# Attention sums normed with features on partitions, halves packed by transfers

## What was changed

The values get sixteen columns of ones in place of one, so that each head's product holds 16 features and 16 equal copies of its sum, on 32 partitions. Nothing of them is turned by PE any more. ACT copies the product out of PSUM, eight transfers per half group put features and sums into two packed tiles with the same 64 partitions, and DVE takes the reciprocal of 64x512 sums and multiplies 64x512 features by it, at slots 13 and 26 of the group's 32. The last half group is packed by PE with picking matrices.

The maxima are split into three by POOL, turned by three bf16 matmuls in the ring of score banks, and copied out by ACT as one more use of that ring. So the side uses are maxima and outputs alone; their slots move from before tiles 0 and 2 to tiles 1 and 3 of four, ten maxima of the next-but-one group are made ahead in place of seven.

Before attention: the transposes of the normalised input use two pairs of banks in turn, the search for the threshold has its steps as constants (two operations of DVE less a round), the first head features have two buffers, ACT normalises expert 0's rows.

```diff
-VW = HD + 1
+VW = 2 * HD
-BEFORE_TILE = (0, 2)
+BEFORE_TILE = (1, 3)
-AHEAD = 7
+AHEAD = 10
...
-    seq = [] if last and g == NG - 1 else [("max", n, 1) for n in range(AHEAD, MAXES)] + [("neg",)]
+    seq = [] if last and g == NG - 1 else [("max", n, 1) for n in range(AHEAD, MAXES)]
...
-    extra[22] = ("norm", 0)
     if g == 0 and not first:
-        extra |= {9: ("turn", 0), 13: ("out", 0), 18: ("turn", 1), 26: ("out", 1)}
+        extra |= {8: ("out", 0), 19: ("out", 1)}
...
+def ring_stream(n):
+    return {} if n == B * NG - 1 else {25: ("neg",)}
+
+def scaled_at(n):
+    return ({13: 2 * n - 1} if n else {}) | {26: 2 * n}
...
+            def pack(number):
+                n, half = divmod(number, 2)
+                g = n % NG
+                sp.wait_ge(s["pv_done"], number + 1)
+                if number >= 4:
+                    sp.wait_ge(s["norm_done"], number - 3)
+                for j in range(G4):
+                    row = g % 2 * G4 * HD + j * HD
+                    for place, first_row in ((OT[row:row + HD, g // 2, half * 512:(half + 1) * 512], LO * j), (sums[row:row + HD, half, :], LO * j + HD)):
+                        sp.dma_start(place, pvs[first_row:first_row + HD, half, :]).then_inc(s[f"pack_in{half}"], 16)
...
+            def split_maxima(n, count):
+                pool.wait_ge(s["side_done"], count)
+                if n > 0:
+                    pool.wait_ge(s["exp_done"], 1 if n == 1 else ring_use(n - 2, 25) + 1)
+                m = nmax[:, n % 2, :]
+                chain(nc.gpsimd.tensor_copy(nsplit[:, 0, :], m))
+                chain(nc.gpsimd.tensor_tensor(out=nrest, in0=m, in1=nsplit[:, 0, :], op=ALU.subtract))
+                chain(nc.gpsimd.tensor_copy(nsplit[:, 1, :], nrest))
+                nc.gpsimd.tensor_tensor(out=nsplit[:, 2, :], in0=nrest, in1=nsplit[:, 1, :], op=ALU.subtract).then_inc(s["neg_split"], 1)
...
+            def ring_copy(r):
+                act.wait_ge(s["sc_ready"], r + 1)
+                nc.scalar.activation(nparts, PS[0:3 * MAXES, ring_bank(r), 0:P], ACT.Copy).then_inc(s["exp_done"], 1)
...
-                        o4 = PS[:, bank, :].rearrange("p (t h d) -> p t h d", t=4, h=G4)
-                        chain(nc.vector.reciprocal(rsum[:, half, :, :], o4[:, :, :, HD]))
-                        nc.vector.tensor_tensor(out=dst, in0=o4[:, :, :, 0:HD], in1=rsum[:, half, :, :].unsqueeze(3).broadcast_to([P, 4, G4, HD]),
...
+            def divide(number):
+                n, half = divmod(number, 2)
+                g = n % NG
+                dve.wait_ge(s[f"pack_in{half}"], (n + 1) * 8 * 16)
+                rows = slice(g % 2 * G4 * HD, (g % 2 + 1) * G4 * HD)
+                packed = OT[rows, g // 2, half * 512:(half + 1) * 512]
+                inverse = sums[rows, half, :]
+                nc.vector.reciprocal(inverse, inverse).then_inc(s["inverse_done"], 1)
+                dve.wait_ge(s["inverse_done"], number + 1)
+                nc.vector.tensor_tensor(out=packed, in0=packed, in1=inverse, op=ALU.mult).then_inc(s["norm_done"], 1)
...
+            def ring_turn(r, n):
+                ring_wait(r)
+                pe.wait_ge(s["neg_split"], n + 2)
+                for part in range(3):
+                    ins = mm(PS[MAXES * part:MAXES * (part + 1), ring_bank(r), 0:P], nsplit[:, part, :], ident_b[:, :], start=True, stop=True)
+                ins.then_inc(s["sc_ready"], 1)
...
-                elif u[0] == "norm":
-                    pe.wait_ge(s["pv_done"], 2 * n + 1 if u[1] == 0 else 2 * n)
-                    for t in range(4):
-                        ins = nc.tensor.transpose(PS[:, bank, t * P:(t + 1) * P], pvs[:, u[1], t * P:(t + 1) * P], ident)
-                elif u[0] == "turn":
-                    for kb in range(KB):
-                        for t in range(4):
-                            ins = nc.tensor.transpose(PS[:, bank + kb, t * P:(t + 1) * P], O[:, u[1] * 4 + t, kb * P:(kb + 1) * P], ident)
...
+                elif u[0] == "pick":
                     pe.wait_ge(s["pv_done"], 2 * n + u[1])
+                    for part in range(2):
+                        ins = mm(PS[G4 * HD:P, bank, part * 256:(part + 1) * 256], picks[:, part, :], pvs[:, 1, u[1] * 256:(u[1] + 1) * 256], start=True, stop=True)
```

More of the change, by code:

```diff
@@ L108, in side_stream, with ring_start, ring_number, ring_use @@
 def side_stream(g, first, last):
-    seq = [] if last and g == NG - 1 else [("max", n, 1) for n in range(AHEAD, MAXES)] + [("neg",)]
+    seq = [] if last and g == NG - 1 else [("max", n, 1) for n in range(AHEAD, MAXES)]
     if not (last and g >= NG - 2):
-        seq = seq[:-1] + [("max", 0, 2), ("max", 1, 2)] + seq[-1:] + [("max", n, 2) for n in range(2, AHEAD)]
+        seq += [("max", n, 2) for n in range(AHEAD)]
+    assert len(seq) <= SLOTS
     extra = {}
-    if not (first and g == 0):
-        extra[6] = ("norm", 1)
-    extra[22] = ("norm", 0)
     if g == 0 and not first:
-        extra |= {9: ("turn", 0), 13: ("out", 0), 18: ("turn", 1), 26: ("out", 1)}
+        extra |= {8: ("out", 0), 19: ("out", 1)}
     if last and g == NG - 1:
[L120 to L130, removed]
+        extra |= {27: ("out half", 0), 28: ("out half", 1), 30: ("out early",)}
+    return [([extra[slot]] if slot in extra else []) + seq[slot:slot + 1] for slot in range(SLOTS)]
+def ring_stream(n):
+    return {} if n == B * NG - 1 else {25: ("neg",)}
+def scaled_at(n):
+    return ({13: 2 * n - 1} if n else {}) | {26: 2 * n}
+def ring_start(n):
+    return 1 + sum(TILES + len(ring_stream(m)) for m in range(n))
+def ring_number(n, tile):
+    return ring_start(n) + tile + sum(2 * slot <= tile for slot in ring_stream(n))
+def ring_use(n, slot):
+    return ring_number(n, 2 * slot) - 1
+def ring_bank(r):
+    last = ring_start(B * NG - 1)
+    if r >= last:
+        return (6, 7, *(SCORES[(last + m + 2) % 3] for m in range(3)))[(r - last) % 5]
+    return SCORES[(r + 2) % 3]
 def uses(first, last):
@@ L317, in program, with turn_bank @@
         assert 10 + 2 * (FIRST_THIRD - 1) == NT and BISECT - FIRST_THIRD + 1 == 15
+        def turn_bank(c):
+            return 6 if c in (1, 3) else 0
         def third_bank(k):
             return 4 + k % 2 * 2
[L322 to L327, removed]
+        lead_uses = [("max", n, 2) for n in range(AHEAD)]
         LEAD = MAXES + len(lead_uses)
@@ L361, in program @@
         TAIL = side_base(B - 1) + sum(uses(False, True))
-        tail_uses = [(kind, a) for kind in ("norm late", "turn late", "out late") for a in range(2)]
-        TAIL_BANKS = (6, 7, 0, 1, 4, 5)
+        tail_uses = [(kind, a) for kind in ("pick", "out late") for a in range(2)]
+        TAIL_BANKS = (6, 7, 4, 5)
         @block.sync
@@ L477, in attend_row @@
                         sp.dma_start(out[bass.ds((b - 1) * S, S), :].rearrange("(t p) d -> p t d", p=P), outs).then_inc(s["out_out"], 16)
+                    n = b * NG + g
+                    if n > 0:
+                        pack(2 * n - 1)
                     if g == 2:
                         load_base(b)
+                    if g == 0 and not first:
+                        sp.wait_ge(s["side_done"], side_base(b) + at_use(("out", 0), 0, first, last))
+                    pack(2 * n)
                     if not (last and g == NG - 1):
-                        load_aug((g + 1) % NG, side_base(b) + at_use(("neg",), g, first, last))
+                        load_aug((g + 1) % NG, ring_use(b * NG + g, 25))
                     if not last:
-                        sp.wait_ge(s["sc_ready"], (b * NG + g + 1) * TILES)
+                        sp.wait_ge(s["sc_ready"], ring_start(b * NG + g + 1))
                         load_qk(b + 1, g)
@@ L618, in add_bias, with attend_row @@
                                         op=ALU.add).then_inc(s["accb_done"], 1)
[L620 to L624, removed]
-                        add_bias(b + 1)
-            values_row(0, True)
-            for b in range(1, B):
-                values_row(b, False)
+            def attend_row(b, first, last):
+                for g in range(NG):
+                    n = b * NG + g
+                    if 1 <= n < B * NG - 1:
+                        pool.wait_ge(s["pv_ready"], n * PAIRS_G)
+                        copy_values(*divmod(n + 1, NG))
+                    if g == 2:
+                        add_bias(b + 1)
+                    if n < B * NG - 1:
+                        split_maxima(n + 1, side_base(b) + at_use(("max", MAXES - 1, 1), g, first, last))
+            attend_row(0, True, False)
+            for b in range(1, B - 1):
+                attend_row(b, False, False)
+            attend_row(B - 1, False, True)
         @block.scalar
@@ L746, in head_high, with first_rows @@
                 act.wait_ge(s["h0_done"], n + 1)
-                if n > 0:
-                    act.wait_ge(s["h0_out"], 128)
-                nc.scalar.activation(parts_h0[:, 0, :], rot[:, 0, :], ACT.Copy).then_inc(s["h0_hi"], 1)
```

(100 more changed lines are left out.)

126 lines of the change are left out of this document (54 added, 72 removed).

## What the kernel has to compute

```python
attn = jnp.einsum('bhqd,bhkd->bhqk', query, key) / scale
attn = jax.nn.softmax(attn, axis=-1)
out = jnp.einsum('bhqk,bhkd->bhqd', attn, value)
out = out.transpose(0, 2, 1, 3).reshape(b, s, d_model)
return out @ Wo_w + Wo_b

x = L0_attn_x
xn = _layernorm(x, axis=-1)
x = x + _L0_attn_ref(xn, ...) + _L0_ffn_ref(xn, ...)
```

## Where the time went without the edit

| what | value |
|---|---|
| median of 3 runs | 1159.24 us (1157.92 to 1160.91) |
| the profiled execution | 1158.73 us, span 1156.7 us |
| PE busy | 1115.6 us (96%) |
| DVE busy | 817.9 us (71%) |
| ACT busy | 681.1 us (59%) |
| POOL busy | 191.8 us (17%) |
| granted clock of PE, from 60 us on | 1.00 |
| 676 to 720 us: PE, DVE, ACT busy | 43.26, 38.15, 33.16 of 44 us |
| PE transposes of the norm (L1389) from 480 us on | x112, 18.4 us busy |
| PE transposes of the turn (L1393) from 480 us on | x56, 7.6 us busy |

### Its profile

The page is one execution under the profiler, slowest core; times in us unless marked ns, Lnnn a source line. Parts: engine busy times, 40 slices in busy tenths (PEclk is TensorE's granted clock), DMA queues, the critical chain, the costliest instruction groups (busy, mean ns, idle before and its releaser), DMA issues.

```text
span 1156.7 us, 27142 instructions
## 1 busy us (share of the span) xinstructions
PE 1115.6 (96%) x11816; PEld 520.3 (45%) x11816; DVE 817.9 (71%) x1172; ACT 681.1 (59%) x1258; POOL 191.8 (17%) x146
## 2 busy tenths in 40 slices
PE   7999989999999999999999999999999999999998
PEld 6743456666666533333343333334333334433333
DVE  7489743444333888888887888888788888788802
ACT  4765431111111377777766777776677776577794
POOL 3623833444422200010000010000001000001000
PEclk8999999999999999999999999999999999999999
DMA  7844795778431102323122350330505303011001
GB/s 235 211 141 150 220 224 170 169 169 169 115 96 18 21 3 56 47 48 58 26 33 34 61 93 12 47 58 2 92 3 93 52 7 57 2 39 39 2 3 37
DMA packets 69223, 90.04 MB, mean 78 GB/s; under 512 B 9776, under 2 KB 52272, under 8 KB 69104
## 3 DMA queue, kind: packets, MB, share of 16 engines
q1 hardware_dynamic: 61728, 75.38, 29.3%
q0 software_dynamic: 7376, 12.92, 5.0%
HBM read 58.36 MB, written 29.52 MB: 76 GB/s over the span
## 4 chain that ended last, share of the span: by engine, by line
PE 83%; DVE 8%; DMA 2%; ACT 2%; POOL 2%; SPq 1%; issue 1%; ACTq 0%; DVEq 0%; POOLq 0%
PE PS L1368 36%; PE PS L1497 18%; PE PS L1474 8%; PE PS L1453 8%; DVE marks L1028 5%; PE PS L1256 2%; PE PS L1424 2%; PE PS L1389 2%; POOL arena L517 1%; PE PS L1238 1%; PE PS L1441 1%; DMA qk<-arena 1%; ACT expP L802 1%; PE PS L1159 1%; PE PS L1393 1%
## 5 line engine op out<-in xcount | busy, mean ns | idle before, releaser
L1028 DVE TENSOR_REDUCE marks<-PS 128x1 f32<-128x1024 f32 x512 | 604.5, 1219 | 157.5 <-PE PS L1441 87.9
L802 ACT ACTIVATE expP<-PS 128x512 f32<-128x512 f32 x1024 | 531.8, 604 | 222.0 <-PE PS L1368 221.8
L1368 PE MATMUL PS<-arena 96*32 96x512 bf16 (+1 forms) x4096 | 290.9, 380 | 9.3 <-DVE marks L1028 7.3
L1368 PE MATMUL PS<-qkbuf 99*32 99x512 bf16 (+1 forms) x3784 | 271.4, 380 | 7.1 <-DVE marks L1028 5.5
L1497 PE MATMUL PS<-expP,Vg 128*17 128x512 f32 x2048 | 264.6, 592 | 1.9 <-ACT arena L786 1.1
L1368 PEld LDWEIGHTS PS<-arena 96*32 96x32 bf16 (+1 forms) x4096 | 103.2, 95 | 209.4 <-issue 51.1
L1368 PEld LDWEIGHTS PS<-qkbuf 99*32 99x32 bf16 (+1 forms) x3784 | 94.9, 95 | 184.0 <-ACT expP L802 40.0
L775 ACT ACTIVATE arena<-PS,arena 128x512 f32<-128x512 f32 x64 | 43.8, 687 | 181.5 <-PE PS L1453 181.5
L1453 PE MATMUL PS<-arena,expP 128*128 128x512 f32 x256 | 119.5, 592 | 3.3 <-ACT arena L775 3.0
L1474 PE MATMUL PS<-expP,arena 128*128 128x256 f32 x512 | 114.9, 379 | 0.0
L555 POOL COPY Vg<-V 128x544 f32<-128x544 f32 x16 | 10.8, 714 | 607.0 <-PE PS L1497 607.0
(11 more groups left out here) (187 smaller groups left out, 682.3 us busy)
## 6 DMA issues: line engine op xcount, KB each, us to landing
expP<-fc SPq DMA_DIRECT2D x16, 1024.0 KB, 7.4
qkbuf<-qk SPq DMA_DIRECT2D x96, 128.0 KB, 5.2
arena<-qk SPq DMA_DIRECT2D x96, 128.0 KB, 5.5
qk<-arena SPq DMA_DIRECT2D x14, 384.0 KB, 3.6
qk<-arena SPq DMA_DIRECT2D x14, 336.0 KB, 3.0
qkbuf<-x SPq DMA_DIRECT2D x8, 512.0 KB, 8.2
table<-qkbuf POOLq DMA_DIRECT2D x8, 512.0 KB, 7.5
acc<-expP SPq DMA_DIRECT2D x8, 512.0 KB, 3.1
```

Of the source, the lines that this page charges most:

```text
L802: nc.scalar.activation(expP[:, p % RING * PAIRS_KT + i // G4, i % G4, :], PS[:, score_bank(g, tile, last), :], ACT.Exp, scale=SCALE).then_ ...
L1028: return nc.vector.tensor_reduce(nmax[:, which, n], PS[:, bank:bank + 2, :].rearrange("p b k -> p (b k)"), AX.X, ALU.max, negate=True)
L1368: ins = mm(PS[part, bank, :], rows[:, at + part.start:at + part.stop], moving, start=True, stop=True)
```

## Forecast, written ahead of the run

Attention was taken as PE-bound, with divisions on DVE stopping PE. Ordinary groups +35 us, output groups -4, last group -3, tail +2, earlier edits -6 summed to +24 us: 1183 us, range 1162 to 1202.

## Measured

New time over old: 1.0882, so slower.

The changed kernel takes 1261.34 us (1257.55 to 1262.63, 4 runs) against 1158.58 us for the kernel before, run beside it: a ratio of 1.0882, 95% interval 1.087 to 1.0895. That is 103 us slower. The prediction had the side right and the size wrong: 1183 us, with a range up to 1202.

What follows compares the result with a forecast made beforehand.

Steps and rivals of the forecast that it cites:

- the reciprocal's price: On DVE in attention: 6.75 ns an element, so 512 elements take about 3.5 us; with the product, 4.2 us a division.
- The strongest case for the other side: DVE's 512-element reciprocal takes 0.7 us, a division 1.4 us, PE never stops: about 1085 us; chance of faster 0.11.
- each division stops PE, and nothing makes it up: In attention's steady step, each division on DVE stops PE for some 3.2 us, twice a group, never made up later.
- the about 0.9 us that PE has in hand: PE's reserve in attention's steady step, as it can run only two side uses ahead of DVE.
- a stop was taken to cost its own length: In ordinary attention groups, two divisions' stops add 6.4 us to PE's 42.2 us, with nothing further.
- the twelve ordinary groups: Attention groups without outputs: each goes from 45.67 to 48.6 us, 2.9 us longer; +35 us over twelve.
- the groups with outputs: Three attention groups with output work lose their turns and come out 1 to 2 us shorter each, -4 us.
- The edits ahead of attention: Before attention, the edits take a few short waits away, about -6 us.
- The last group with the tail: End of attention: no maxima to hold up, -3 us; the tail's two reciprocals of 256 add 2 us.
- PE loses work: In ordinary attention groups, PE loses 3.9 us of transposes, turned maxima and waits; the ring's small turn returns perhaps 0.4 us.
- more columns of ones cost PE nothing: In attention's value matmuls, columns of ones beyond the first add no PE time, since 512 queries stream either way.

## Review

### Why the prediction had the side right and the size wrong

**The main cause.** The change divides on DVE by a reciprocal of 64x512 in one piece, twice in each of attention's 16 groups. It takes 3.34 us, and with the 0.69 us product behind it DVE makes no maximum for 4 us. PE, which may run only two maxima ahead, stops behind 28 of the 31 divisions, for 3.3 us on average, 93 us in all. During or right after 22 of these stops its granted clock falls from 1.00 to 0.50 for a few microseconds; in all of attention the clock costs another 53.7 us. With the reciprocal alone made a cheap operation of the same shape the kernel took 1126.3 us (one run) in place of 1261.3; the reciprocal is thus worth 135 us, more than the whole loss of 103 us.

**Right: the reciprocal's price.** The prediction drew 6.75 ns an element from reciprocals of 8 and 16 elements and came to 3.5 us for 512 elements. Measured were 3.344 us for 512, 1.757 us for 256 and 0.938 us for 128 elements, 6.3 ns for each further element. The strongest case for the other side, that this slope would not hold and a long reciprocal would take 0.7 us, did not come about; its price of 1085 us was too low as well, since the kernel with the cheap operation took 1126.3. The Trainium skill, "VectorE: DVE Perf Modes", section "First, the fixed hardware budget", says that the reciprocal repeats a hardware division step eight times. The trace agrees that it costs several times what a product of the same shape costs (3.344 against 0.685 us); it doesn't show the steps.

**Right: each division stops PE, and nothing makes it up.** The forecast was 3.2 us a division, from 4.2 us of DVE less the about 0.9 us that PE has in hand; the trace has 28 such stops of 3.3 us on average. Three of them are 4.7 to 5.6 us long because an addition on POOL lengthened the product, for which the forecast had no term; the other 25 take 2.5 to 4.0 us, 3.1 us on average. Cutting the reciprocal into four pieces, two or three maxima apart, took the longest such wait from 5.6 to 1.5 us and the kernel from 1261.3 to 1189.5 us, with 12 us more of reciprocals on DVE.

**Wrong: a stop was taken to cost its own length.** This is the step that failed. The sum priced a division at the 3.2 us of its stop and nothing behind it; it had no term for the clock, since the trace before showed a granted clock of 1.00 through all of attention; but that kernel's PE never waited there for more than 1.1 us at a time. In the changed kernel PE stands still for 2.67 us from 539.4 us on, and from 544 to 547 us the granted clock is 0.50; eight matmuls that took 1.03 us together take 1.82. Lost are 53.7 us, two thirds of the 78 us by which the forecast fell short; the twelve ordinary groups were to become 35 us longer and became 79.7 us longer, and 43.8 us of that are the clock's. With 2.5 us of matmuls of zeros put ahead of each place where PE waits out a division the kernel took 1209.4 us, 52 us less, though DVE's work and the lateness of PE's useful work stayed. The Trainium skill says of this clock in "TensorE: Matmul & The Clock Gate", section "What's actually happening": "the default state is throttled, and activity releases the throttle." This case's trace agrees, at 0.50 after the stop at 539 us. But six of the 28 stops, among them one of 3.40 us before 467.11 us, were followed by no lower clock, so a stop of this length doesn't always pay, and what decides it stays open.

**Wrong: the groups with outputs.** The three groups that also multiply by the output weights were to lose their turns and come out 4 us shorter in all, stops included. They came out 9.6 us longer, 59.2 us each in place of 56.0. The work taken from them was worth 5.1 us each (50.9 us with the cheap operation), where the forecast needed some 8 us. The divisions cost 8.3 us each, of which 2.5 us are the clock's, where the forecast had 6.4 us.

**Wrong in small ways.** The edits ahead of attention were to save 6 us; the first exponential starts at 397.4 us in place of 393.4, 4 us later, for a reason that was not followed. The last group with the tail was to become 1 us shorter. From the copy of the product ahead of it to the end it took 52.8 us in place of 47.2; with the cheap operation it took 48.5 us. In the changed kernel PE waits there 3.0 us for the last product ahead of the outputs, whose reciprocal waits for transfers that SP issues one after another, sixteen in 21.11 us; 2.4 us are lost by the clock. The two tail reciprocals hold PE for 2.5 us in both.

**Right: PE loses work.** From 395 us on PE's busy time without the clock's part fell by 41.0 us (737.4 to 696.4 us). The forecast took 3.9 us from each of twelve ordinary groups and put 0.4 us back, 42 us in all, in transposes and waits together, and the turns (7.6 us busy before) besides. The ordinary group without the long division came out at 42.9 us, near the 42.2 us of the sum. That more columns of ones cost PE nothing held too: a matmul of the values takes 596 ns on average with 32 columns and the cheap operation, and took 592 ns with 17. With the long division and its product added to the kernel before, and nothing else changed, that kernel took 1273.9 us (one run); the changed kernel's 1261.3 us is only 13 us better, so what the packing saves is small beside what its division costs.

### What to carry to other kernels

Price an operation that moves to another engine in its new shape, and ask how long that engine then answers nobody: here two pairs of banks covered about 1 us, not 4. Then add what a stop of PE does after it ends: look whether the granted clock falls, and count the matmuls behind it at the slow price. Look also for work of PE that needs nothing of DVE: in the kernel before, a division added beside the 3.7 us of output matmuls stopped PE hardly at all (1.2 us more in a group of two divisions, where groups without outputs lost 10.0 us). A long operation in pieces, spread over the group, is the remedy that was tried on the changed kernel; it doesn't help below the engine's sum of work, which here was itself too much (groups of 46.9 us and more with the pieces, 45.7 us before the change).

### What the runs showed of the hardware that was not expected

- A stop of PE of 2.67 us was followed, about 1.9 us after PE was back at work, by about 3.4 us at half the granted clock; at another stop, of 5.62 us, it fell while PE still stood. Of 28 stops of 2.5 to 5.6 us behind divisions, 22 had such a fall, and six, of 2.53 to 3.41 us, had none. In all of attention the low clock took 53.7 us, against 93 us for these stops themselves.
- Matmuls with zero weights, which compute nothing, keep the clock: 319 of them, 2.5 us per division, made the kernel 52 us faster.
- A DVE operation on SBUF alone can be held up by a POOL operation for as long as that lasts: a 64x512 multiplication by a constant took 4.80 us in place of 0.42 us beside POOL's 4.52 us addition of 128x2048, and in the changed kernel a product took 2.66 us in place of 0.69 us beside such an addition. A reciprocal that was running when the addition began took its usual 3.35 us. The Trainium skill, "SBUF — State Buffer", section "SBUF: two separate sides", says that the two engines share a pair of ports which one of them holds for a whole instruction. The rows of the multiplication and the product agree with it: each ended 0.3 to 0.6 us after POOL's addition did.
